# Retention and shared expert between the expert tiles, expert rows scattered to a place per token

### Which function is being tuned?

```python
def _L0_attn_ref(x, Wq, bq, Wk, bk, Wv, bv):
    q = x @ Wq + bq; k = x @ Wk + bk; v = x @ Wv + bv
    # D[i, j] = g^(i-j) for i >= j, else 0; cross_scale = g^(i+1); kv_scale = g^(C-1-i)
    def step(Sstate, qkv):
        attn = jnp.einsum('bhid,bhjd->bhij', qi, ki) * D
        inner = jnp.einsum('bhij,bhjd->bhid', attn, vi)
        cross = jnp.einsum('bhid,bhde->bhie', qi * cross_scale[:, :, None], Sstate)
        S_new = chunk_decay[:, None, None] * Sstate + jnp.einsum('bhjd,bhje->bhde', ki * kv_scale[:, :, None], vi)
        return (S_new, inner + cross)

def _moe_forward(x, gate_w, w_gate_up, w_down, ws_gate_up, ws_down):
    scores = softmax(x @ gate_w.T)
    topk_w, topk_ids = jax.lax.top_k(scores, 6)
    topk_w = topk_w / (jnp.sum(topk_w, axis=-1, keepdims=True) + EPS)
    # for each chosen expert e, FFN = 176:
    #   routed += topk_w[e] * (silu(x @ w_gate[e].T) * (x @ w_up[e].T)) @ w_down[e].T
    shared = (silu(x @ ws_gate.T) * (x @ ws_up.T)) @ ws_down.T       # FFN = 352
    return routed + shared

xn = _layernorm(x)
out = x + attn(xn) + moe(xn)
```

### Which lines change?

The order of work and the layout change, and some of the arithmetic with them:

- A plan says which piece of the shared expert or of the retention TensorE issues between the down product of tile t-1 and the activation transpose of tile t. Tiles 2 to 13 have one half (gate or up) of a shared product each. Chunks 0 to 4 of the retention are spread over the even tiles from 14 to 62, in five pieces each. Chunks 5 to 7 follow the last tile.
- The pieces have four PSUM banks of their own (ps4 to ps7). The tiles keep four: one that both transposes share, two for gate and up, one for the down product.
- The retention's scores, the shared down product and the key transposes use plain float32. The scores multiply one head's 32 rows at a time; the decay is put into queries and keys by GpSimd, and VectorE applies only a causal mask.
- Each token's row in the table gets, beside the 64 expert shares, the place (0 to 5) of each expert among the token's six. GpSimd scatters each tile's rows with an indirect DMA to row 6 * token + place of `parts`. At the end each chunk is one linear load of 128 x 1536 numbers, summed in three additions; GpSimd sums two chunks of the eight.
- One overflow tile instead of two, a ring of 12 weight slots instead of 16, w1 and w2 packed anew (the down weights in w2, 96 rows of 2 x 256), 8 buffers of expert rows instead of 4. The tile loops are written out instead of looped.

```diff
-EXTRA = 2
+EXTRA = 1
-RING = 16
+RING = 12
+FIRST_LOADS = 6
-F1 = P
+F1 = 96
-Y_BUFS = 4
+Y_BUFS = 8
+PARTS = 5
+PLAN = {}
+for _m in range(6):
+    PLAN[2 + 2 * _m] = (("shared_gate", _m),)
+    PLAN[3 + 2 * _m] = (("shared_up", _m),)
+LOOP_CHUNKS = 5
+for _c in range(LOOP_CHUNKS):
+    for _k, _p in enumerate(("keys", "scores", "shared_down", "values0", "values1")):
+        PLAN[14 + 10 * _c + 2 * _k] = ((_p, _c),)
+TAIL_CHUNKS = range(LOOP_CHUNKS, NC)
...
+        XA, Y, D0 = 0, 3, 4
...
@block.sync
-            for n in range(2):
-                sp.dma_start(x_again[:, 4 * n:4 * n + 4, :], resid_v[:, 4 * n:4 * n + 4, :]).then_inc(x_again_in, 16)
+            for c in range(NC):
+                if c >= PARTS:
+                    wait_summed(c - PARTS)
+                sp.dma_start(part_sb[:, c % PARTS, :], parts_v[:, c, :]).then_inc(parts_in[c % PARTS], 16)
...
@block.gpsimd
+            def scatter(t):
+                b = t % Y_BUFS
+                pool.wait_ge(y_sb, t + 1)
+                pool.wait_ge(sidx_ready, t + 1)
+                pool.indirect_dma_start(
+                    out=parts, out_offset=bass.IndirectOffsetOnAxis(ap=sidx[:, t:t + 1], axis=0),
+                    in_=y[:, b, :], in_offset=None,
+                    bounds_check=T * TOPK - 1, oob_is_err=False).then_inc(y_out[b], 16)
-            def gather_parts(c):
-                if c >= SUM_CHUNKS:
-                    pool.wait_ge(parts_read, c - SUM_CHUNKS + 1)
-                for k in range(TOPK):
-                    pool.indirect_dma_start(
-                        out=part_sb[c % SUM_CHUNKS][:, k, :], out_offset=None, in_=routed,
-                        in_offset=bass.IndirectOffsetOnAxis(ap=key_idx[:, c * 8 + k:c * 8 + k + 1], axis=0),
-                        bounds_check=TILES * P, oob_is_err=False).then_inc(parts_in[c % SUM_CHUNKS], 16)
...
+            for t in range(TILES):
+                if t + AHEAD < TILES:
+                    pool.wait_ge(sidx_ready, t + 1)
+                    if t + AHEAD >= E:
+                        pool.wait_ge(extra_ready, t + AHEAD - E + 1)
+                    gather(t + AHEAD)
+                if t >= 2:
+                    scatter(t - 2)
+                if t < 4:
+                    scale_q(t // 2, t % 2)
+                elif t < 4 + 2 * NC:
+                    if t % 2 == 0:
+                        add_bias((t - 4) // 2)
+                    else:
+                        scale_keys((t - 5) // 2)
...
@block.scalar
+            for t in range(TILES):
+                if t + 3 < TILES:
+                    split_w(t + 3)
+                for piece, n in PLAN.get(t - 1, ()):
+                    if piece == "shared_gate":
+                        shared_silu(n)
+                    elif piece == "keys":
+                        evac_keys(n)
+                if t + 1 < TILES:
+                    silu(t + 1)
+                if t + 2 < TILES:
+                    evac_xT(t + 2)
+                if t >= 1:
+                    evac_y(t - 1)
+                evac_aT(t)
...
@block.vector
+            def mask_scores(c):
+                dve.wait_ge(s_ps, c + 1)
+                if c >= 1:
+                    dve.wait_ge(o_ps, c)
+                for h in range(HG):
+                    ins = V.tensor_tensor(pT[:, h, :].rearrange("p (g i) -> p g i", g=NG),
+                                          ps[D0 + h][:, 0:NG * P].rearrange("p (g i) -> p g i", g=NG),
+                                          c_32("causal").unsqueeze(1).to_broadcast([P, NG, P]), ALU.mult)
+                ins.then_inc(p_sb, 1)
+            def next_state(c):
+                m = c % SEQ_CHUNKS
+                dve.wait_ge(st_ps, states_before(c) + 1)
+                if c >= 1:
+                    dve.wait_ge(o_ps, c)
+                new, old, got = state[:, m % 2, :], state[:, (m + 1) % 2, :], ps[D0 + 2][:, 0:H]
+                if m == 0:
+                    V.tensor_tensor(new, got, c_32("bdg"), ALU.mult).then_inc(st_sb, 1)
+                else:
+                    link(V.tensor_tensor(new, got, old, ALU.add))
+                    V.tensor_tensor(new, new, c_32("bdg"), ALU.mult).then_inc(st_sb, 1)
+            for t in range(TILES):
+                if t + 2 < TILES:
+                    w_low(t + 2)
+                for piece, n in PLAN.get(t - 1, ()):
+                    if piece == "shared_up":
+                        shared_product(n)
+                    elif piece == "scores":
+                        mask_scores(n)
+                    elif piece == "keys" and n % SEQ_CHUNKS < SEQ_CHUNKS - 1:
+                        next_state(n)
+                    elif piece == "values1":
+                        add_out(n)
+                if t + 2 < TILES:
+                    x_low(t + 2)
+                if t + 1 < E:
+                    gate_up(t + 1, of_expert(t + 1, H))
+                    scatter_index(t + 1, of_expert(t + 1, H + E))
...
+            for c in TAIL_CHUNKS:
+                mask_scores(c)
+                if early:
+                    sum_parts(early.pop(0))
+                add_out(c)
...
+            for c in TAIL_CHUNKS:
+                if c not in POOL_SUMS:
+                    sum_parts(c)
...
@block.tensor
+            def shared_half(m, o, done):
+                n, f = m // 3, m % 3
+                w = fw_of(f)
+                at = o * FS + f * FSP
+                if m >= 2:
+                    pe.wait_ge(sact_sb, m - 1)
+                for k in range(NG):
+                    ins = mm(ps[D0 + 2 * (m % 2) + o][0:w, :], sgu_sb[:, k, at:at + w], xnT[:, k, n * 512:(n + 1) * 512],
+                             start=(k == 0), stop=(k == NG - 1))
+                ins.then_inc(done, 1)
+            def keys_and_state(c):
+                pe.wait_ge(keys_ready, c + 1)
+                if c >= 1:
+                    pe.wait_ge(p_sb, c)
+                else:
+                    pe.wait_ge(sact_sb, 6)
+                for g in range(NG):
+                    ins = nc.tensor.transpose(ps[D0 + 3][:, g * P:(g + 1) * P], kv[:, c, g * P:(g + 1) * P], ident)
+                ins.then_inc(kT_ps, 1)
+                if c % SEQ_CHUNKS < SEQ_CHUNKS - 1:
+                    for g in range(NG):
+                        ins = mm(ps[D0 + 2][:, g * P:(g + 1) * P], kv[:, c, g * P:(g + 1) * P],
+                                 kv[:, c, H + g * P:H + (g + 1) * P], start=True, stop=True)
+                    ins.then_inc(st_ps, 1)
+            def scores(c):
+                pe.wait_ge(kT_sb, c + 1)
+                pe.wait_ge(q_scaled, 2 * (c // 4) + 2)
+                if states_before(c + 1):
+                    pe.wait_ge(st_sb, states_before(c + 1))
+                if c >= 1:
+                    pe.wait_ge(o_sb, c)
+                else:
+                    pe.wait_ge(extra_ready, EXTRA)
+                for g in range(NG):
+                    for h in range(HG):
+                        part = slice(h * D, (h + 1) * D)
+                        ins = mm(ps[D0 + h][:, g * P:(g + 1) * P], kT[part, c % 2, g * P:(g + 1) * P],
+                                 qT[part, g, c * P:(c + 1) * P], start=True, stop=True)
+                ins.then_inc(s_ps, 1)
+            def shared_down(c):
+                pe.wait_ge(p_sb, c + 1)
+                pe.wait_ge(sact_sb, 3 * (c // 4) + 3)
+                for f in range(3):
+                    w = fw_of(f)
+                    mm(ps[D0][:, 0:H], sact[0:w, f, c * P:(c + 1) * P], sdn_sb[0:w, f, :], start=(f == 0), stop=False)
+            def values(c, g):
+                m = c % SEQ_CHUNKS
+                if m > 0:
+                    mm(ps[D0][:, g * P:(g + 1) * P], qT[:, g, c * P:(c + 1) * P],
+                       state[:, (m + 1) % 2, g * P:(g + 1) * P], start=False, stop=False)
+                for h in range(HG):
+                    at = g * P + h * D
+                    ins = mm(ps[D0][:, at:at + D], pT[:, h, g * P:(g + 1) * P], kv[:, c, H + at:H + at + D],
+                             start=False, stop=(h == HG - 1 and g == NG - 1))
+                if g == NG - 1:
+                    ins.then_inc(o_ps, 1)
+            def tile_trans_x(t):
+                if t >= 1:
+                    pe.wait_ge(xlo_sb, t)
+                if t >= 3:
+                    pe.wait_ge(aT_sb, t - 2)
+                trans_x(t, rows_in[t % AHEAD], 16 * (t // AHEAD + 1), t % AHEAD)
+            def tile_trans_act(t):
+                pe.wait_ge(xlo_sb, min(t + 3, TILES))
+                trans_act(t, t % 2)
+            for t in range(TILES):
+                if t + 1 < TILES:
+                    tile_gate_up(t + 1)
+                if t + 2 < TILES:
+                    tile_trans_x(t + 2)
+                if t >= 1:
+                    tile_down(t - 1)
...
+                for piece, n in PLAN.get(t, ()):
...
+                tile_trans_act(t)
+            tile_down(TILES - 1)
...
+            for c in TAIL_CHUNKS:
+                keys_and_state(c)
```

(190 more changed lines are left out.)

822 lines of the change are left out of this document (230 added, 592 removed).

### What did one profiled run look like?

The page is one execution under the profiler, slowest core; times in us unless marked ns, Lnnn a source line. Parts: engine busy times, 40 slices in busy tenths (PEclk is TensorE's granted clock), DMA queues, the critical chain, the costliest instruction groups (busy, mean ns, idle before and its releaser), DMA issues.

```text
span 342.7 us, 6243 instructions
## 1 busy us (share of the span) xinstructions
PE 301.7 (88%) x1528; PEld 227.1 (66%) x1528; DVE 222.6 (65%) x509; ACT 179.2 (52%) x467; POOL 165.0 (48%) x150
## 2 busy tenths in 40 slices
PE   8878778999999999999999999998873478857995
PEld 7635656777777777777777777743533378756894
DVE  4589358756665566556665788858943755927567
ACT  1675065777677767777677776654343122122110
POOL 1467367343334333343334430209888886787610
PEclk9999699999999999999999999999997576566556
DMA  6997129998988999999999993123122333232300
GB/s 199 382 348 264 33 66 349 358 297 292 296 250 281 300 300 288 293 303 296 304 293 291 320 347 99 48 69 116 49 71 68 92 94 88 83 105 77 93 16 31
DMA packets 35702, 68.09 MB, mean 199 GB/s; under 512 B 6203, under 2 KB 22919, under 8 KB 35664
## 3 DMA queue, kind: packets, MB, share of 16 engines
q1 hardware_dynamic: 29856, 52.35, 46.3%
q0 software_dynamic: 5824, 15.48, 14.7%
HBM read 59.61 MB, written 12.32 MB: 210 GB/s over the span
## 4 chain that ended last, share of the span: by engine, by line
PE 62%; DVE 12%; POOL 11%; issue 10%; DMA 3%; ACT 0%; SPq 0%; POOLq 0%; DVEq 0%
PE ps L1204 21%; PE ps L1233 12%; PE ps L1232 8%; POOL w_split L451 6%; PE ps L1214 4%; PE ps L1190 4%; DVE aT L1055 3%; PE ps L1302 3%; POOL early_w L451 3%; PE ps L1316 2%; DVE one_hots L768 2%; DMA digits<-table,gcol 2%; PE ps L1348 2%; DMA x_slab<-in_x 1%; POOL sact_lo L517 1%
## 5 line engine op out<-in xcount | busy, mean ns | idle before, releaser
L442 POOL DMA_INDIRECT digits<-table,gcol x66 | 69.6, 1054 | 111.0 <-DVE gcol L938 102.9
L1204 PE MATMUL ps<-w_split,xT_both 128*128 128x352 f32 x396 | 81.7, 341 | 1.4 <-ACT xT_both L581 1.4
L1204 PEld LDWEIGHTS ps<-w_split,xT_both 128*128 128x128 f32 x396 | 62.1, 188 | 23.3 <-issue 23.0
L813 DVE SCALAR_TENSOR_TENSOR act<-ps,digits,sg 128x176 f32<-128x176 f32 x64 | 25.6, 400 | 54.5 <-ACT sg L587 51.6
L821 DVE TENSOR_TENSOR w_split<-w_ring,w_split 128x704 fp32r<-128x704 f32 x66 | 58.4, 884 | 1.5 <-ACT w_split L575 0.5
L575 ACT CAST w_split<-w_ring 128x704 fp32r<-128x704 f32 x66 | 51.8, 784 | 0.0
L600 ACT COPY y<-ps 128x256 f32<-128x256 f32 x66 | 24.6, 373 | 43.4 <-PE ps L1233 42.7
L1233 PE MATMUL ps<-w_slab,aT 48*128 48x256 f32 x132 | 45.9, 428 | 0.0
L675 ACT ACTIVATE qbd_hi<-x_slab,k 128x128 fp32r<-128x128 f32 x64 | 20.5, 390 | 47.7 <-PE ps L1316 47.7
L451 POOL DMA_INDIRECT w_split<-routed,key_idx x36 | 38.6, 1071 | 12.8 <-issue 9.8
L1232 PE MATMUL ps<-w_ring,aT 128*128 128x256 f32 x132 | 39.7, 382 | 0.0
(11 more groups left out here) (172 smaller groups left out, 477.6 us busy)
## 6 DMA issues: line engine op xcount, KB each, us to landing
w_ring<-in_w SPq DMA_DIRECT2D x66, 480.0 KB, 4.1
routed<-y SPq DMA_DIRECT2D x66, 128.0 KB
w_slab<-in_w SPq DMA_DIRECT2D x66, 48.0 KB, 4.7
digits<-table,gcol POOLq DMA_INDIRECT x66, 4.8
x_slab<-in_x SPq DMA_DIRECT2D x4, 256.0 KB, 3.4
table<-tab_slab POOLq DMA_DIRECT2D x1, 1024.0 KB, 8.4
resid<-in_x SPq DMA_DIRECT2D x1, 1024.0 KB, 8.6
tab_slab<-resid SPq DMA_DIRECT2D x2, 512.0 KB, 4.4
```

The source lines that it names most:

```text
L442: pool.indirect_dma_start(out=rows[:, r, :], out_offset=None, in_=table, in_offset=bass.IndirectOffsetOnAxis(ap=gcol[:, r:r + 1], axis=0), ...
L1204: ins = mm(ps[2 + k % 2][:, 0:2 * F], rr(a[:, k % 2, h * P:(h + 1) * P]), rr(b[:, k % (2 if b is w_lo else 4), h * 2 * F:(h + 1) * 2 * F]) ...
```

### How long did it take before?

| stretch, us | TensorE | VectorE | ScalarE | GpSimd | granted clock | DMA share |
|---|---|---|---|---|---|---|
| 40 to 60 | 17.03 | 13.02 | 10.90 | 11.73 | 0.94 | 0.56 |
| 120 to 160 | 40.00 | 24.03 | 28.93 | 14.97 | 1.00 | 0.93 |
| 200 to 240 | 38.16 | 31.39 | 23.82 | 12.69 | 1.00 | 0.36 |
| 260 to 270 | 5.33 | 4.84 | 3.08 | 8.32 | 0.54 | 0.23 |
| 300 to 310 | 6.31 | 2.37 | 2.41 | 7.98 | 0.66 | 0.33 |
| 330 to 343 | 8.66 | 8.83 | 0.00 | 0.00 | 0.63 | 0.06 |
| whole span | 301.7 | 222.6 | 179.2 | 165.0 | | |

### What happened to the run time?

The changed kernel takes 304.13 us (median of 4 runs, 301.39 to 304.37) against 345.09 us in the same sessions. The profiled execution has a span of 302.6 us. Some executions of a kernel run in a slower state; a time is the median of all of them and a ratio compares the fast ones alone, so a ratio can differ from the quotient of the two times.

A forecast was written before the change was run, and what follows sets the result against it. The prediction took TensorE to limit the expert tiles and GpSimd's 48 gathers, which the change removes, to pace the old tail. Tiles ending near 291 us, 40 us behind them and 2 us between span and time gave about 332 us, range 320 to 345.

The forecast's parts named there:

- 50 + 177 + 51 + 14: Tile stage: tiles start at 50, 65 tiles and their start 177, inserted work 51, stalls 14; said to end near 291 us.
- the bad case: All 65 tiles: single banks expose the whole 0.8 us of eviction and low part, 38 us more, time near 365 us.
- The tail: Behind the tiles: three serial chunks of 9 to 10 us, then three sums of 2.5 us and the store, 40 us.
- The start of the tiles: Before the tile stage: tiles start at 50 us.
- 65 tiles of 2.66 us and their start 177: Tile stage without inserted work or stalls: 65 tiles at 2.66 us each, with their start, take 177 us.
- The inserted work: Between tiles on TensorE: 48 shared-expert instructions, 21 us, and five retention chunks of 6 us, 30 us; 51 us together.
- The stalls: Tile stage: 0.2 us on each of 28 tiles with nothing inserted, 6 us, plus 8 us for VectorE's masks; 14 us.
- The strongest way to slower: All 65 tiles: 0.8 us of eviction and low part exposed, unfilled by inserted work; 38 us more, near 365 us.

### Why was the prediction right in direction and wrong in size?

**The main cause of the gain.** Before, 114.4 us followed the last tile's work. They were paced in large part by 48 indirect gathers of GpSimd, about 1.3 us from one to the next and so 62 us, with TensorE busy for 53 to 63% at a clock of 0.54 to 0.66. After, 41.7 us follow, and the tile stage grew by 32.2 us only. Both halves of the change are needed. With all eight retention chunks put back behind the tiles the kernel took 340.05 us; with the linear loads at the end replaced by 48 gathers, 1.3 us from one to the next, it took 340.56 us. Undoing either one gives back 36 of the 41 us, because the tail is as long as the longer of its two chains. What the plain float32 products and the new place of the shared expert are worth by themselves, no run separates.

**How far off.** The forecast was 332 us, 28 us above the measured time. The tiles were to end near 291 us and ended at 260.95; what follows them came out 2 us longer than forecast. The terms as written, 50 + 177 + 51 + 14, add up to 292 us, and the bad case, 38 us more than 332, to 370 us and not 365.

**The tail: nearly right.** I had three serial chunks of 9 to 10 us, three sums and a store, 40 us. The chunks took 11.3, 10.8 and about 10 us, at a granted clock of 0.50 to 0.72, the sums 2.2 us each, and the whole 41.7 us.

**The start of the tiles: nearly right.** Forecast 50 us, measured 48.3 us.

**The step that failed: "65 tiles of 2.66 us and their start 177".** I carried the old tile's time over as if its products were unchanged. But the new packing splits the 176 down rows into 96 and 80, where they were 128 and 48, and with 48 rows TensorE loses 0.2 us at the 48-row product (0.63 us for 0.43) and 0.2 us at the next full one (the gate-up group took 1.17 us for 0.97). Without that a tile is 2.28 us of TensorE work. So 65 tiles are 148 us and not 173, 25 us less. The first tiles took about 9 us more than that and the last 3 us more, where I had allowed 4 us, so the whole term came out near 160 us, some 17 us below mine. The first tiles' share is mostly their clock: gate-up groups took 2.00 to 2.11 us at a granted clock of 0.53 to 0.61.

The run that shows the cause: the new kernel with 48 of the 80 rows multiplied, thus with less work, took 317.27 us, 13 us more. A tile with one gate or up product of the shared expert inserted went from 4.00 to 4.38 us. A tile with nothing inserted went only from 2.54 to 2.61 us, as it waits anyway for the PSUM bank that both its transposes use, which is why 65 x 0.4 = 26 us did not come back in full.

The Trainium skill, "TensorEngine Tiling (Array Packing)", section "Key Properties", says that changing the tiling mode drains the TensorE, and its section "Overview" counts a contract dimension of at most 64 among the small ones that tiling is for. The 0.2 us at either border agree with a drain. That the 48-row product runs in such a mode is an inference that no run here tests; only 48 against 80 rows was tried, so where the border lies was not measured. "TensorE: Matmul & The Clock Gate" of the Trainium skill, section "Step-by-step: what each phase is for", says of the weight load that row count doesn't matter for its timing. The trace agrees: a load took 195 ns with 96 rows and 194 ns with 80 in the new kernel, and 188 ns with 48 in their place. What grew is the idle time ahead of the loads, 22.2 us over the 65 products of 48 rows where it was 3.8 us with 80.

**The inserted work: 51 us forecast, about 43 measured.** Twelve shared halves took 1.72 us each, 20.6 us, as forecast. A chunk took 4.2 to 4.7 us instead of 6, mostly because its eight score products of 32 rows took 0.66 us together, where I had counted up to 1.76 us. The pieces of one chunk in the chain of waits (keys and state, scores, shared down product, one of two groups of values):

```profile
143.54 0.45 PE ps L1065 x4
...
149.15 0.66 PE ps L1081 x16
...
154.78 1.30 PE ps L1090 x6
...
161.15 0.81 PE ps L1099 x8
```

**The stalls: right in kind.** I gave 14 us to the waits for the PSUM bank that both transposes now share, and to VectorE's masks; what is left of the tile stage for them is about 9 us. The weight loads of the activation transpose waited 15.9 us for VectorE's low part of the rows over the whole kernel, part of it behind other work. A tile with nothing inserted takes 2.54 us where TensorE needs 2.28. The strongest way to slower, ScalarE's eviction and VectorE's low part exposed on all tiles, did not come: on tiles with inserted work that wait is filled.

**What would have warned me.** The trace of the kernel before showed the weight loads idle for 21.9 us ahead of the 48-row product and 23.0 us ahead of the gate-up group, 0.33 us each time, with no engine named:

```profile
PEld ps L1204 <- issue: 23.0, 66, 0.8
PEld ps L1233 <- issue: 21.9, 66, 0.3
```

That is 0.68 us a tile, of which 0.39 came back; the rest did not lengthen the tile. The same repair in the old kernel brings nothing: with 80 rows, 32 of them zero, it took 344.7 us, because the tile then waited for its stores, 40.2 us in sum, with the DMA engines at 0.92. Only together with lighter loads, a quarter of the bytes of the larger weight load left out, did it show, 336.06 us; the lighter loads alone gave 343.41 us. In the new kernel no engine waits for a store of the rows between 70 and 255 us, and the 0.4 us counts. Two things differ there that no run separates: the inserted work spreads the tiles to 3.3 us on average (212.7 / 65), with the DMA engines 0.85 busy from 100 to 200 us in place of 0.93, and there are eight row buffers instead of four.

**A limit that I did not count.** The scatter gives GpSimd a second indirect transfer a tile, and two in a row took 2.64 us, more than the 2.28 us of TensorE. In the new kernel the inserted work hides that. With the retention chunks taken out from between the tiles, 33 tiles in a row took 2.77 us each, in a chain of waits through GpSimd's gather and scatter.

### What carries over to other kernels?

When an engine-bound loop is followed by a latency-bound tail, price the tail's work twice: at the loop's clock and inside its waits, and in the tail's own chain; and look for every chain of the tail, since moving one alone may return nothing. Read the loop's period product by product before carrying it over to a changed kernel: a repeated short idle before a weight load with no releaser can be a cost of the shape, and a new packing may remove it. A second limit just behind the first decides whether such a repair shows, so price what the change adds to every other engine per turn of the loop, here the scatter on GpSimd. Spreading the loop with useful work may get such a limit out of the way.

### What was not expected of the hardware?

- A product of 48 rows between full ones takes longer than one of 80: 0.63 against 0.43 us, and 0.2 us more for the next full product (1.91 against 1.72 us). Padding 48 rows with zeros to 80 in the old kernel brought the product to 0.43 us and the gate-up group to 0.98.
- Sixteen score instructions of 32 rows and 128 columns took 0.66 us in one chunk, 0.04 us each, where four of 128 rows and 128 columns (the state products) took 0.45 us, 0.11 us each.
- Two indirect transfers of a tile kept GpSimd for 2.64 us, 1.02 us for each and 0.3 us to the next, longer than TensorE's 2.28 us of work on the tile.
- In the first tiles after, some VectorE operations took several times their usual time while GpSimd worked on SBUF inputs too: one split of weights took 2.46 us (the group's mean is 0.92 us). It cost the chain a few us. "SBUF — State Buffer" of the Trainium skill, section "SBUF: two separate sides", says that the two engines' shared port pair is an exclusive lock, so that the loser is fully blocked. The rows agree in one respect: the split ended at 61.42 us, 0.76 us after GpSimd's operation at 60.66, about its own usual length. They do not show which of the two had the lock first. In the timeline of the kernel after:

```profile
58.96 2.46 DVE L722 TENSOR_TENSOR w_split<-w_ring,w_split 128x704 fp32r<-128x704 f32 x1
...
59.39 1.27 POOL L425 TENSOR_TENSOR qT<-qT,k 128x512 f32<-128x512 f32 x1
```
